# Order of TensorE's small matmuls in a linear-attention and expert kernel: first scores ahead of the states' products, quarter tiles within chunks, transpositions and one projection moved

## Chip, cores and metric

One core of one Trainium2 chip runs the whole program in one launch. The metric is device time in microseconds; the kernel before is given by the median of three runs. One execution of it was recorded by the profiler, and all rows below are from that one.

## The reference, cut to what matters

The input is 8 sequences of 512 tokens with 128 features. Each sequence passes a linear attention of 16 heads of 64 features, worked on as 8 pairs of heads, then a first residual, a norm and a small feed-forward part; all tokens together then pass a mixture of 8 experts of which each token takes two.

```
Q, K = elu(x @ Wq) + 1, elu(x @ Wk) + 1;  V = x @ Wv        # x is the first norm's output
S = cumsum(K_t V_t^T), z = cumsum(K_t)                      # over the tokens of a sequence, per head
out = (Q S) / max(Q z, 1e-6);  x = x + out @ Wo
h = layernorm(x);  x = x + gelu(h @ Wf1) @ Wf2
x = layernorm(x_in + x);  then the experts, and a last layernorm
```

The running sum is computed by chunks of 128 tokens: inside a chunk as masked scores times values, across chunks as queries times the state that the chunks before it left.

## The kernel before

Every engine has its own list of instructions, written out by hand, which it works off in that order; engines meet through semaphores (`wait_ge`). The main loop runs over 8 sequences `b` and, in each, over 8 steps `p`, one for each pair of heads; `g = 8 b + p` counts the pairs. A step of TensorE, `step(b, p)` of `tensor`, holds for pair `g`: `scores` (keys times queries, into `banks_sc`), `keys_t` (three transpositions of the keys), then for pair `g + 1` the projections `q_proj` and `k_proj` (three matmuls of 512 columns each), `v_proj`, and for the pairs behind it `columns` and `across` (pair `g - 1`), `otr` (the transposition of pair `g - 1`'s output, into the second bank of `banks_sc`) and `wo_acc` (the output's projection, pair `g - 2`).

`columns` has two loops: L573 makes the states' increments, L580 the products within chunks (16 matmuls for a pair, each with 128 rows of keys and 64 columns of queries). `across`, L595, adds the products with the states (12 matmuls of 64 rows and 64 columns).

The first feed-forward part of sequence `b - 1` is spread over the steps of sequence `b`: its transposition `y_t` and residual (DVE, `residual1`, L1257) lie in step 2, the norm (`norm2`, L1232) and `h2_t` in step 3, its first layer (`ffn1`) at the end of step 3 and its Gelu (L929) at the head of ScalarE's step 4. The first norm of sequence `b + 1` is transposed in step 3 by `front_t` (L499), and ScalarE scales it (`front_scale`, L911).

ScalarE's list in a plain step is: copy of the transposed keys, two activations for q (L966, L968), two for k (L972, L974), copy of v, and `ot_high`, which copies the output of `otr` out of `banks_sc`. In half of the steps `ot_high` first saves it to `o_raw` and rounds it to `oT_hi` from there; in the others it rounds it straight out of the bank, and DVE's `ot_low` (L1216) reads the bank again, so that the bank is free only after DVE. DVE's list in a step is: states (L1386, L1388), `ot_low`, the part of the feed-forward work, `normalise` (L1372 to L1376), `mask` (L1361, it reads all scores), and the two `phi` (L1345), which finish q and k.

In odd chunks the tokens' halves stand in swapped order; `y_copy` on ScalarE puts them back with two copies.

Of the kernel before, what the change touches and what calls it, by code (L numbers as in the profile page):

```python
# [30 lines left out]
P = 128  # L31
# [33 lines left out]
def build(nc, x_d, ln1_g, ln1_b, wq_d, wk_d, wv_d, wo_d, ln2_g, ln2_b, wf1_d, wf2_d,  # L65
# [5 lines left out]
    with ExitStack() as ctx:  # L71
# [227 lines left out]

        def saved(g):  # L300

            return (g + 1) % PAIRS in (7, 0, 1, 4) and g + 1 < B * PAIRS

        def saves(g):

# [151 lines left out]
        def _(pe):  # L457
# [45 lines left out]

            def otr(g):
                pe.wait_ge(o_sb, g + 1)
                turn(bkF, lambda c: on[:, c, :]).then_inc(ot_mm, 1)

            def wo_acc(g):
                p = g % PAIRS
# [53 lines left out]

            HEADS = [slice(h * DH, (h + 1) * DH) for h in range(2)]

            def columns(g):

                b, p = g // PAIRS, g % PAIRS
                pe.wait_ge(kt_sb, g + 1)
                pe.wait_ge(v_sb, 2 * CH * b + (CH if p < PAIRS // 2 else 2 * CH))  # L570
                for c in range(CH - 1):
                    for h, hs in enumerate(HEADS):
                        mm = pe.matmul(bkC[hs, blk(c, DV1)], ktok[:, c, hs],  # L573
                                       va[:, c, 2 * p + h, :], start=True, stop=True)
                mm.then_inc(u_mm, 1)
                pe.wait_ge(a_msk, g + 1)
                for c in range(CH):
                    for h in range(2):
                        for rows in HEADS:
                            pe.matmul((bkG, bkH)[h][rows, blk(c, DV1)], am[h][:, c, rows],  # L580
                                      va[:, c, 2 * p + h, :], start=(c == 0), stop=False)

            def across(g):

                cur = g % 2
                for c in range(1, CH):
                    if c < CH - 1:
                        pe.wait_ge(s_part, 2 * g + c)
                    else:
                        pe.wait_ge(s_sb, g + 1)  # L590
                    if c == 2 and g + 1 < B * PAIRS:
                        pe.wait_ge(v_sb, min(CH + g + 1, 2 * CH * B))
                    for n, rows in enumerate(HEADS):
                        for h, hs in enumerate(HEADS):
                            mm = pe.matmul((bkG, bkH)[h][rows, blk(c, DV1)], qT[cur][hs, blk(2 * c + n, DH)],  # L595
                                           state[hs, c - 1, :], start=False, stop=(c == CH - 1))
                mm.then_inc(o_mm, 1)

            def scores(g):
                def part(c, n, queries):  # L600
                    at = slice(c * P + queries.start, c * P + queries.stop)
                    for h, hs in enumerate(HEADS):
                        mm = pe.matmul((bkE, bkF)[h][HEADS[n], at], kT[g % 2][hs, blk(2 * c + n, DH)],  # L603
                                       qT[g % 2][hs, at], start=True, stop=True)
                    return mm

                for c in range(0, CH, 2):
                    part(c, 0, slice(0, P))
                    part(c + 1, 1, slice(0, P))
                    part(c, 1, HIGH)  # L610
                    mm = part(c + 1, 0, LOW)
                mm.then_inc(sc_mm, 1)

            def keys_t(g):
                for c in range(CH - 1):
# [23 lines left out]
            def step(b, p):  # L639
# [3 lines left out]
                npar, np_ = (g + 1) // PAIRS % 2, (g + 1) % PAIRS  # L643
                if g > 0:
                    columns(g - 1)
                    if p == 2 and not first:
                        a_free(g - 1)
                        y_t(b - 1, bkA)
                    if p == 3 and not last:
                        b_free(g - 1)  # L650
                        front_t(b + 1)
                    across(g - 1)

                if g == 0:
                    pe.wait_ge(k_phi, 1)
                if g > 1 and saved(g - 2):
                    pe.wait_ge(ot_raw, saves(g - 2))
                elif g > 1:
                    pe.wait_ge(ot_lo, g - 1)
                if p == 4 and not first:  # L660
                    pe.wait_ge(gelu_sb, b * NF)
                scores(g)
                if g == 0:
                    v_proj(0, 0, CH - 1, bkY)
                if p == 0 and b > 1:
                    pe.wait_ge(cnt_sb, b)
                if p != 3:
                    keys_t(g)

                if not first:  # L670
                    if p == 3:
# [5 lines left out]
                if p == 1 and g > 1:  # L677
                    wo_acc(g - 2)
                if nxt:
                    a_read = {2: [(x1_sb, b)], 5: [(y2_sb, b)], 7: [(lg_sb, b)]}.get(p, [])  # L680
                    for what, count in a_read:
                        if not first:
                            pe.wait_ge(what, count)
                    if g == 0:
                        pe.wait_ge(wlo, 4)
                    q_proj(npar, np_)
                if p in (5, 6):
                    wo_acc(g - 2)
                if nxt:
                    if p == 3 and not last:  # L690
# [7 lines left out]
                    k_proj(npar, np_)  # L698
                if g == 2:
                    pe.wait_ge(wof_lo, 1)  # L700
                if g > 1 and p not in (1, 5, 6):
                    wo_acc(g - 2)
                if p == 3:
                    if not first:
                        pe.wait_ge(h232_sb, b)
                    keys_t(g)
# [14 lines left out]
                if not first:  # L721
                    if p == 3:
                        a_free(g)
                        ffn1(b - 1, 0, bkA)
                        b_free(g)
                        ffn1(b - 1, 1, bkB)
                        pe.wait_ge(v_sb, CH + g + 1)
                        ffn1(b - 1, 2, bkE)
                        pe.wait_ge(ot_lo, g)
                        ffn1(b - 1, 3, bkF)  # L730
                    if p == 4:
                        a_free(g)
                        ffn2(b - 1, bkA)
                    if p == 6:
                        a_free(g)
                        gate(b - 1, bkA)
                    if p == 7 and not last:
                        pe.wait_ge(kt_sb, g + 1)
                        ranks(b - 1, bkC[:, (CH - 1) * P:CH * P])
# [155 lines left out]
        def _(act):  # L895
# [2 lines left out]

            def y_copy(b):
                act.wait_ge(wo_mm, PAIRS * (b + 1))  # L900
                to, at = (a.rearrange("p (c m j) -> p c m j", m=2, j=P) for a in (colT, bkY[:, :]))
                copy(to[:, :, 0, :], at[:, :, 0, :])
                to, at = (a[:, :, 1, :].rearrange("p c (m j) -> p c m j", m=2) for a in (to, at))
                copy(to, at[:, :, ::-1, :]).then_inc(yT_sb, 1)

            def front_scale(b, reuse):

# [297 lines left out]
        def _(dve):  # L1205
# [192 lines left out]
            def step(b, p):  # L1398
# [9 lines left out]
                if not first:  # L1408
                    if p == 0 and b > 1:
                        place(b - 2, bkC[:, (CH - 1) * P:CH * P])  # L1410
                    if p == 2:
                        residual1(b - 1, bkA)
                    if p == 3:
                        norm2(b - 1)
                    if p == 4:
# [5 lines left out]
                if g > 0:  # L1421
                    normalise(g - 1)
                mask(g)
                if last:
                    if p == 0:
                        plan_full_tiles()
# [545 lines left out]
```

## Time and profile before

| what | value |
|---|---|
| median of 3 runs | 670.93 us (670.41 to 671.26) |
| the profiled execution's own time | 669.67 us |
| its span | 667.9 us |
| TensorE busy | 647.3 us, 97% |
| VectorE (DVE) busy | 529.4 us, 79% |
| ScalarE (ACT) busy | 446.4 us, 67% |

The attention's 64 steps fill about the first 500 us of the span, the experts' tiles the rest. A step is read from the start of its first L573 to the start of the next step's. Matmuls overlap in the array, so the distance from one group's start to the next group's start says what a group costs, not the length in its row.

### The profile page before, as it was taken

To read this page: it belongs to the slowest core of one execution; us is meant where nothing else is said; L and a number is where in the kernel's file an instruction comes from. 1 tells how busy PE (TensorE), PEld (TensorE's weight loads), DVE (VectorE), ACT (ScalarE), POOL (GpSimd) and SP (SyncE) were. 2 spreads that over 40 slices of the span, in tenths; PEclk is the share of its full clock that TensorE was granted. 3 is DMA by queue.
4 is the path that set the end of the run, shared out by engine and by line. 5 is a ranking of instruction groups with operands and counts; after the bars stand their busy time and mean duration, and the time that the engine had idled before them with its cause. 6 is when DMAs were issued, how large, how long until landed. Compare 5 with 4: busy or idle time off the path is not lost.

```text
span 667.9 us, 23411 instructions
## 1 busy us (share of the span) xinstructions
PE 647.3 (97%) x9380; PEld 552.2 (83%) x9380; DVE 529.4 (79%) x1568; ACT 446.4 (67%) x888; POOL 250.3 (37%) x285
## 2 busy tenths in 40 slices
PE   7999999999999999999999999999989999999995
PEld 6788878888888888788888888887779999999983
DVE  6877888887898788888878987888888788566684
ACT  5766685679557766866785577577646666666656
POOL 6400014135114312340352143123305767766675
PEclk9999999999999999999999999999999999999999
DMA  7440010011101000100111010001041234354446
GB/s 221 147 89 2 3 34 18 18 35 34 33 12 58 18 19 19 50 18 18 34 35 34 12 38 6 18 20 34 2 114 35 74 102 130 105 152 137 148 147 193
DMA packets 46956, 40.30 MB, mean 60 GB/s; under 512 B 9153, under 2 KB 41537, under 8 KB 46849
## 3 DMA queue, kind: packets, MB, share of 16 engines
q1 hardware_dynamic: 37264, 25.78, 14.1%
q0 software_dynamic: 4784, 10.39, 4.6%
q10 hardware_dynamic: 4800, 2.62, 1.4%
q8 instruction: 76, 1.25, 0.8%
q14 instruction: 32, 0.25, 0.1%
HBM read 23.12 MB, written 15.66 MB: 58 GB/s over the span
## 4 chain that ended last, share of the span: by engine, by line
PE 70%; DVE 15%; ACT 9%; issue 2%; DMA 1%; POOL 1%; DVEq 0%; SPq 0%; ACTq 0%; POOLq 0%
PE banks_o L786 9%; PE banks_sc L603 5%; PE banks_o L580 5%; PE bank_u L616 4%; PE banks_o L595 3%; PE bank_q L460 3%; PE bank_q L464 3%; PE bank_q L461 3%; DVE work L1345 3%; PE bank_u L573 3%; PE bank_k L460 2%; PE banks_sc L474 2%; ACT work L974 2%; PE banks_sc L460 2%; PE bank_k L464 2%
## 5 line engine op out<-in xcount | busy, mean ns | idle before, releaser
L1804 POOL DMA_INDIRECT routed_rows<-routed,slot x64 | 63.1, 985 | 139.6 <-DVE slot L1341 104.7
L897 ACT ACTIVATE work<-bank_u 128x384 f32<-128x384 f32 x64 | 31.4, 491 | 71.9 <-PE bank_u L616 71.6
L1361 DVE TENSOR_TENSOR work<-banks_sc,causal 128x1024 f32<-128x1024 f32 x64 | 77.7, 1215 | 0.0
L786 PE MATMUL banks_o<-w,work 128*128 x624 | 76.2, 276 | 0.1
L786 PEld LDWEIGHTS banks_o<-w,work 128*128 128x128 f32 x624 | 73.0, 192 | 0.5 <-issue 0.3
L580 PE MATMUL banks_o<-v_aug,work 128*64 128x65 f32 x2048 | 70.7, 222 | 0.0
L580 PEld LDWEIGHTS banks_o<-v_aug,work 128*64 128x64 f32 x2048 | 65.3, 138 | 0.0
L1345 DVE SCALAR_TENSOR_TENSOR work<-bank_k,work 128x512 f32<-128x512 f32 x64 | 44.1, 689 | 21.0 <-ACT work L974 21.0
L1345 DVE SCALAR_TENSOR_TENSOR work<-bank_q,work 128x512 f32<-128x512 f32 x64 | 43.9, 686 | 18.8 <-ACT work L968 18.4
L603 PE MATMUL banks_sc<-work 64*64 64x128 f32 (+1 forms) x2048 | 55.4, 246 | 3.3 <-DVE oT_lo L1216 2.5
L1794 POOL TENSOR_TENSOR gT_lo<-work,gT_hi 128x512 fp32r<-128x512 f32 x28 | 37.2, 1348 | 50.4 <-DVE gT_hi L1275 50.4
L603 PEld LDWEIGHTS banks_sc<-work 64*64 64x64 f32 x2048 | 49.0, 134 | 6.0 <-DVE oT_lo L1216 3.9
L1907 POOL DMA_INDIRECT expert_results<-work,xg_more x40 | 40.6, 1016 | 19.2 <-issue 10.4
L966 ACT ACTIVATE work<-bank_q 128x512 f32<-128x512 f32 x64 | 38.4, 599 | 14.1 <-PE bank_q L464 13.7
L1907 POOL DMA_INDIRECT expert_results<-work x38 | 38.5, 1013 | 21.4 <-ACT work L1106 13.7
L1376 DVE TENSOR_TENSOR work<-banks_o,rden 128x512 f32<-128x512 f32 x64 | 44.3, 692 | 2.2
L968 ACT ACTIVATE work<-work 128x512 f32<-128x512 f32 x64 | 40.5, 633 | 2.0
L974 ACT ACTIVATE work<-work 128x512 f32<-128x512 f32 x64 | 40.4, 631 | 2.0
L1772 POOL TENSOR_SCALAR ve<-mv 128x4 f32<-128x4 f32 x24 | 4.7, 194 | 96.9 <-DVE mv L1226 96.6
L595 PE MATMUL banks_o<-state,work 64*64 64x65 f32 x1536 | 38.2, 227 | 1.3 <-DVE state L1386 1.3
L972 ACT ACTIVATE work<-bank_k 128x512 f32<-128x512 f32 x64 | 37.4, 584 | 3.1 <-PE bank_k L464 2.8
L474 PEld LDWEIGHTS banks_sc<-ident,work 128*128 128x128 f32 x256 | 31.9, 141 | 8.5
(336 smaller groups left out, 1825.9 us busy)
## 6 DMA issues: line engine op xcount, KB each, us to landing
work<-in_L_attn_x SPq DMA_DIRECT2D x16, 256.0 KB, 3.1
xg_more<-routed_rows SPq DMA_DIRECT2D x20, 132.0 KB, 2.3
work<-routed_rows SPq DMA_DIRECT2D x19, 132.0 KB, 2.3
stage<-in_L_ffn_w SPq DMA_DIRECT2D x8, 256.0 KB, 2.7
moe_input<-routed SPq DMA_DIRECT2D x8, 256.0 KB, 2.2
work<-moe_input ACTq DMA_DIRECT2D x8, 256.0 KB
v_aug<-expert_results SPq DMA_DIRECT2D x4, 512.0 KB, 6.3
out<-work SPq DMA_DIRECT2D x6, 256.0 KB, 4.3
```

What stands on the lines that cost most here:

```text
L460: pe.matmul(out, w[0][:, wcols], m[0][:, mcols], start=first, stop=False)
L474: mm = pe.transpose(out[:, blk(c)], src(c), ident[:, :])
L580: pe.matmul((bkG, bkH)[h][rows, blk(c, DV1)], am[h][:, c, rows], va[:, c, 2 * p + h, :], start=(c == 0), stop=False)
L595: mm = pe.matmul((bkG, bkH)[h][rows, blk(c, DV1)], qT[cur][hs, blk(2 * c + n, DH)], state[hs, c - 1, :], start=False, stop=(c == CH - 1))
L603: mm = pe.matmul((bkE, bkF)[h][HEADS[n], at], kT[g % 2][hs, blk(2 * c + n, DH)], qT[g % 2][hs, at], start=True, stop=True)
L786: mm = pe.matmul(Y[t % 2][:, blk(k)], hTe[t % 2][:, f, blk(k)], w2[:, bass.ds(e[t] * F + f * D, D)], start=(f == 0), stop=(f == NF - 1))
L974: act.activation(e_k, e_k, ACT.Exp, scale=-1.0).then_inc(k_exp, 1)
L1345: return dve.scalar_tensor_tensor(out=out, in0=pre[:, :], scalar=0.0, in1=e, op0=ALU.max, op1=ALU.add)
L1361: dve.tensor_tensor(am_all.rearrange("p (x m) s -> p x (m s)", m=2), sc_banks.rearrange("p (x s) -> p x s", s=2 * P), causal[:, :, :].rear ...
L1376: dve.tensor_tensor(on.rearrange("p c (h j) -> p h c j", h=2), o4[:, :, :, 0:DH], rden[:, :].rearrange("p (h c) -> p h c", h=2).unsqueeze( ...
L1804: pool.indirect_dma_start(rows_d, bass.IndirectOffsetOnAxis(slot[:, k, c:c + 1], 0), routed[:, c, k, :], None).then_inc(sct, 16)
L1907: pool.indirect_dma_start(res_d, bass.IndirectOffsetOnAxis(xg[n][:, k, D:D + 1].bitcast(U32), 0), yw[t % YRING][:, k, :], None).then_inc(r ...
```

## The change

What it does, part by part:

- `scores` is split: the first two chunks' scores are issued ahead of `across`, the others behind it. The waits for the keys, for v's copy and for the bank (`ot_raw`) now stand ahead of all of them, and `across` no longer waits for v.
- The output of `otr` is saved to `o_raw` in every step but the last one, not in half of them.
- Of the 16 products within chunks 12 keep their 128 rows; 4 shrink to the 64 rows of keys that are not masked. `landing` says in which half of a bank a half chunk's output comes to lie, so that neighbours in the order use different quarters of the array. `otr` writes chunks 2 and 3 with their halves swapped back, and `y_copy` is one plain copy.
- `y_t` (step 2) and `front_t` (step 3) move from the place between `columns` and `across` to the place behind the keys' transposition, or behind the scores where step 3 transposes the keys later.
- In step 2 of all sequences but the first, `q_proj` moves behind `k_proj` and `wo_acc`; DVE's `residual1` moves behind `mask`. In step 3 `wo_acc` goes ahead of `k_proj`.

```diff
         def saved(g):
-            return (g + 1) % PAIRS in (7, 0, 1, 4) and g + 1 < B * PAIRS
+            return g + 1 < B * PAIRS
...
             def otr(g):
                 pe.wait_ge(o_sb, g + 1)
-                turn(bkF, lambda c: on[:, c, :]).then_inc(ot_mm, 1)
+                for c in range(CH):
+                    at = bkF[:, blk(c)].rearrange("p (m j) -> p m j", m=2)
+                    mm = pe.transpose(at if c < CH // 2 else at[:, ::-1, :], on[:, c, :], ident[:, :])
+                mm.then_inc(ot_mm, 1)
...
+            def landing(c, n):
+                return HEADS[c // 2 if n == c % 2 else 1 - c // 2]
...
                 pe.wait_ge(a_msk, g + 1)
+                for cs in ((0, 2), (1, 3)):
+                    for h in range(2):
+                        for c in cs:
+                            pe.matmul((bkG, bkH)[h][landing(c, 1 - c % 2), blk(c, DV1)], am[h][:, c, HEADS[1 - c % 2]],
+                                      va[:, c, 2 * p + h, :], start=(cs == (0, 2)), stop=False)
+                for c in (0, 2, 1, 3):
+                    h = 1 - c % 2
+                    pe.matmul((bkG, bkH)[h][landing(c, c % 2), blk(c, DV1)], am[h][:, c, HEADS[c % 2]],
+                              va[:, c, 2 * p + h, :], start=False, stop=False)
                 for c in range(CH):
-                    for h in range(2):
-                        for rows in HEADS:
-                            pe.matmul((bkG, bkH)[h][rows, blk(c, DV1)], am[h][:, c, rows],
-                                      va[:, c, 2 * p + h, :], start=(c == 0), stop=False)
+                    h = c % 2
+                    pe.matmul((bkG, bkH)[h][landing(c, c % 2), blk(c, DV1)], am[h][HEADS[h], c, HEADS[h]],
+                              va[HEADS[h], c, 2 * p + h, :], start=False, stop=False)
...
                 if g > 0:
                     columns(g - 1)
-                    if p == 2 and not first:
-                        a_free(g - 1)
-                        y_t(b - 1, bkA)
-                    if p == 3 and not last:
-                        b_free(g - 1)
-                        front_t(b + 1)
-                    across(g - 1)
...
+                pe.wait_ge(k_phi, g + 1)
+                if g > 0:
+                    pe.wait_ge(v_sb, min(CH + g, 2 * CH * B))
+                if g > 1:
                     pe.wait_ge(ot_raw, saves(g - 2))
                 if p == 4 and not first:
                     pe.wait_ge(gelu_sb, b * NF)
-                scores(g)
+                if g > 0:
+                    scores(g, (0,))
+                    across(g - 1)
+                    scores(g, (2,))
...
                 if p != 3:
                     keys_t(g)
+                if p == 2 and not first:
+                    y_t(b - 1, bkA)
+                if p == 3 and not last:
+                    front_t(b + 1)
...
+                if p == 2 and not first:
+                    pe.wait_ge(x1_sb, b)
+                    q_proj(npar, np_)
...
             def y_copy(b):
                 act.wait_ge(wo_mm, PAIRS * (b + 1))
-                to, at = (a.rearrange("p (c m j) -> p c m j", m=2, j=P) for a in (colT, bkY[:, :]))
-                copy(to[:, :, 0, :], at[:, :, 0, :])
-                to, at = (a[:, :, 1, :].rearrange("p c (m j) -> p c m j", m=2) for a in (to, at))
-                copy(to, at[:, :, ::-1, :]).then_inc(yT_sb, 1)
+                copy(colT, bkY[:, :]).then_inc(yT_sb, 1)
...
-                    if p == 2:
-                        residual1(b - 1, bkA)
...
                 mask(g)
+                if p == 2 and not first:
+                    residual1(b - 1, bkA)
```

TensorE's list in step 2 of sequence 3, from the products within chunks to v's projection. Before (`bank_q<-ident` is `y_t`, `bank_u<-ident` the keys' transposition, `bank_y` is `wo_acc`):

```order
L580 MATMUL banks_o<-v_aug,work 64x65 x15
L474 MATMUL bank_q<-ident,work 128x128 [waits yT_sb,q_phi]
...
L595 MATMUL banks_o<-state,work 64x65 [waits s_sb]
...
L603 MATMUL banks_sc<-work 64x128 [waits ot_raw]
...
L616 MATMUL bank_u<-ident,work 128x128 x3
L460 MATMUL bank_q<-hT_hi,wq_hi 128x512 [waits x1_sb]
...
L460 MATMUL bank_k<-hT_hi,wk_hi 128x512
...
L460 MATMUL bank_y<-oT_hi,wo_hi 128x512 [waits yT_sb,ot_lo]
...
L486 MATMUL banks_sc<-wv_hi,hT_hi 128x512 [waits a_msk]
```

The same step in the changed kernel, where L598 are the four products of 64 rows, L611 is `across`, L619 `scores`, L633 the keys' transposition:

```order
L598 MATMUL banks_o<-v_aug,work 64x65 x4
L619 MATMUL banks_sc<-work 64x128 [waits ot_raw,v_sb,k_phi]
...
L611 MATMUL banks_o<-state,work 64x65 [waits s_sb]
...
L619 MATMUL banks_sc<-work 64x128 x4
...
L633 MATMUL bank_u<-ident,work 128x128 x3
L474 MATMUL bank_q<-ident,work 128x128 [waits yT_sb]
...
L460 MATMUL bank_k<-hT_hi,wk_hi 128x512
...
L460 MATMUL bank_y<-oT_hi,wo_hi 128x512 [waits yT_sb,ot_lo]
...
L460 MATMUL bank_q<-hT_hi,wq_hi 128x512 [waits x1_sb]
...
L486 MATMUL banks_sc<-wv_hi,hT_hi 128x512 [waits a_msk]
```

`y_t` went from ahead of `across` to behind the keys, and q's projection from ahead of k's to the place right ahead of v's; the first scores' waits now stand ahead of `across` too.

DVE's list in the same step, in the changed kernel (L1235 is `ot_low`, L1391 to L1395 `normalise`, L1380 `mask`, L1276 `residual1`, L1240 the norm's statistics):

```order
L1235 TENSOR_TENSOR oT_lo<-o_raw,oT_hi 128x512 [waits ot_hi]
L1391 TENSOR_SCALAR den<-banks_o 128x8 [waits o_mm]
L1393 RECIPROCAL rden<-den 128x8 [waits o_den]
L1395 TENSOR_TENSOR work<-banks_o,rden 128x2x4x64 [waits o_den]
L1380 TENSOR_TENSOR work<-banks_sc,causal 128x1024 [waits sc_mm]
L1276 TENSOR_TENSOR work<-bank_q,work 128x512 [waits ld_xres,yt_mm]
L1240 BN_STATS stats<-work 128x6 [waits x1_sb]
```

Before, the residual (there L1257) stood directly behind `ot_low`; it moved behind four instructions. ScalarE's list keeps its order; a copy to `o_raw` is added ahead of the rounding to `oT_hi` in the steps that had none.

## Rows read from the trace of the kernel before

**Rows 1.** Part 1 of the page: busy time, share of the span, instructions.
```profile
PE 647.3 (97%) x9380; PEld 552.2 (83%) x9380; DVE 529.4 (79%) x1568; ACT 446.4 (67%) x888; POOL 250.3 (37%) x285
```

**Rows 2.** Waits of PE, longest in total: sum, times, longest.
```profile
PE banks_sc L603 <- DVE oT_lo L1216: 2.5, 10, 0.3
```

**Rows 3.** Timeline of PE, step 2 of sequence 3: start, length, instructions merged.
```profile
202.60 0.57 PE L573 MATMUL bank_u<-v_aug,work 128*64 128x65 f32 x12
203.00 1.10 PE L580 MATMUL banks_o<-v_aug,work 128*64 128x65 f32 x32
204.04 0.66 PE L474 MATMUL bank_q<-ident,work 128*128 128x128 f32 x4
204.62 0.58 PE L595 MATMUL banks_o<-state,work 64*64 64x65 f32 x24
205.02 0.85 PE L603 MATMUL banks_sc<-work 64*64 64x128 f32 x32
205.80 0.55 PE L616 MATMUL bank_u<-ident,work 128*128 128x128 f32 x3
206.30 0.50 PE L460 MATMUL bank_q<-hT_hi,wq_hi 128*128 128x512 f32 x1
...
207.10 0.40 PE L460 MATMUL bank_k<-hT_hi,wk_hi 128*128 128x512 f32 x1
...
207.80 0.40 PE L460 MATMUL bank_y<-oT_hi,wo_hi 128*128 128x512 f32 x1
...
209.27 0.60 PE L474 MATMUL banks_sc<-ident,work 128*128 128x128 f32 x4
```

**Rows 4.** Timeline of PE: starts of steps 3 and 4, front_t, start of step 5.
```profile
209.80 0.57 PE L573 MATMUL bank_u<-v_aug,work 128*64 128x65 f32 x12
...
211.24 0.66 PE L499 MATMUL bank_k<-ident,work 128*128 128x128 f32 x4
...
220.57 0.57 PE L573 MATMUL bank_u<-v_aug,work 128*64 128x65 f32 x12
...
229.70 0.57 PE L573 MATMUL bank_u<-v_aug,work 128*64 128x65 f32 x12
```

**Rows 5.** Timeline of PEld (weight loads), step 2: products within chunks, and across.
```profile
202.95 1.02 PEld L580 LDWEIGHTS banks_o<-v_aug,work 128*64 128x64 f32 x32
...
204.62 0.44 PEld L595 LDWEIGHTS banks_o<-state,work 64*64 64x64 f32 x24 [0.17 <-DVE state L1388]
```

**Rows 6.** Timeline of ACT, step 2 and its neighbours; in brackets idle time and its releaser.
```profile
203.67 0.59 ACT L897 ACTIVATE o_raw<-banks_sc 128x512 f32<-128x512 f32 x1
204.29 0.63 ACT L897 ACTIVATE oT_hi<-o_raw 128x512 fp32r<-128x512 f32 x1
...
207.30 0.60 ACT L966 ACTIVATE work<-bank_q 128x512 f32<-128x512 f32 x1 [0.42 <-PE bank_q L464]
...
210.10 0.59 ACT L897 ACTIVATE oT_hi<-banks_sc 128x512 fp32r<-128x512 f32 x1
```

**Rows 7.** Timeline of DVE, step 2 and the norm in step 3.
```profile
204.95 0.69 DVE L1216 TENSOR_TENSOR oT_lo<-o_raw,oT_hi 128x512 fp32r<-128x512 f32 x1 [0.29 <-ACT oT_hi L897]
205.56 0.69 DVE L1257 TENSOR_TENSOR work<-bank_q,work 128x512 f32<-128x512 f32 x1
206.16 0.16 DVE L1372 TENSOR_SCALAR den<-banks_o 128x8 f32<-128x8 f32 x1
...
207.20 1.21 DVE L1361 TENSOR_TENSOR work<-banks_sc,causal 128x1024 f32<-128x1024 f32 x1
...
212.02 1.11 DVE L1232 TENSOR_SCALAR work<-work,mv,rstd 128x128 f32<-128x128 f32 x4
```

**Rows 8.** Timeline of ACT from front_scale in step 3 to the last Gelu in step 4.
```profile
211.93 0.78 ACT L911 ACTIVATE work<-bank_k,cols 128x512 f32<-128x512 f32 x1 [0.72 <-PE bank_k L499]
...
213.87 0.78 ACT L920 ACTIVATE work<-bank_u,cols 128x512 f32<-128x512 f32 x1 [0.50 <-PE bank_u L474]
...
221.14 1.10 ACT L929 ACTIVATE work<-banks_sc 128x512 f32<-128x512 f32 x2
```

More of the change, by code:

```diff
@@ L590, in across, with scores @@
                         pe.wait_ge(s_sb, g + 1)
-                    if c == 2 and g + 1 < B * PAIRS:
-                        pe.wait_ge(v_sb, min(CH + g + 1, 2 * CH * B))
-                    for n, rows in enumerate(HEADS):
+                    for n in range(2):
                         for h, hs in enumerate(HEADS):
-                            mm = pe.matmul((bkG, bkH)[h][rows, blk(c, DV1)], qT[cur][hs, blk(2 * c + n, DH)],
+                            mm = pe.matmul((bkG, bkH)[h][landing(c, n), blk(c, DV1)], qT[cur][hs, blk(2 * c + n, DH)],
                                            state[hs, c - 1, :], start=False, stop=(c == CH - 1))
                 mm.then_inc(o_mm, 1)
-            def scores(g):
+            def scores(g, pairs):
                 def part(c, n, queries):
@@ L605, in part @@
                     return mm
-                for c in range(0, CH, 2):
+                for c in pairs:
                     part(c, 0, slice(0, P))
@@ L611, in scores @@
                     mm = part(c + 1, 0, LOW)
-                mm.then_inc(sc_mm, 1)
+                if pairs[-1] == CH - 2:
+                    mm.then_inc(sc_mm, 1)
             def keys_t(g):
@@ L645, in step @@
                     columns(g - 1)
-                    if p == 2 and not first:
-                        a_free(g - 1)
-                        y_t(b - 1, bkA)
-                    if p == 3 and not last:
-                        b_free(g - 1)
-                        front_t(b + 1)
-                    across(g - 1)
-                if g == 0:
-                    pe.wait_ge(k_phi, 1)
-                if g > 1 and saved(g - 2):
+                pe.wait_ge(k_phi, g + 1)
+                if g > 0:
+                    pe.wait_ge(v_sb, min(CH + g, 2 * CH * B))
+                if g > 1:
                     pe.wait_ge(ot_raw, saves(g - 2))
-                elif g > 1:
-                    pe.wait_ge(ot_lo, g - 1)
                 if p == 4 and not first:
                     pe.wait_ge(gelu_sb, b * NF)
-                scores(g)
+                if g > 0:
+                    scores(g, (0,))
+                    across(g - 1)
+                    scores(g, (2,))
+                else:
+                    scores(g, (0, 2))
                 if g == 0:
@@ L679, in step @@
                 if nxt:
[L680 removed]
+                    a_read = {5: [(y2_sb, b)], 7: [(lg_sb, b)]}.get(p, [])
                     for what, count in a_read:
@@ L685, in step @@
                         pe.wait_ge(wlo, 4)
-                    q_proj(npar, np_)
-                if p in (5, 6):
+                    if p != 2 or first:
+                        q_proj(npar, np_)
+                if p in (5, 6) or (p == 3 and g > 2):
                     wo_acc(g - 2)
@@ L700, in step @@
                     pe.wait_ge(wof_lo, 1)
-                if g > 1 and p not in (1, 5, 6):
+                if g > 1 and p not in (1, 3, 5, 6):
                     wo_acc(g - 2)
+                if p == 2 and not first:
+                    pe.wait_ge(x1_sb, b)
+                    q_proj(npar, np_)
                 if p == 3:
@@ L728, in step @@
                         ffn1(b - 1, 2, bkE)
-                        pe.wait_ge(ot_lo, g)
+                        pe.wait_ge(ot_raw, saves(g - 1))
                         ffn1(b - 1, 3, bkF)
```

## The prediction

> **What bounds the kernel now.** The busy times come first: TensorE is busy for 97% of the span, ScalarE for 67% [rows 1]. That alone would say that whatever lightens TensorE or takes a wait from it is gained. The list of waits says how little waiting there is to take: the largest single entry of the main loop is the first score's wait for DVE's low half of the output, 2.5 us in all [rows 2]. The timeline of one step says why ScalarE and DVE still matter. Their work on a pair begins when TensorE delivers a projection and has to be back a fixed number of TensorE's groups later, so I read for each place that the change touches when the needed copy is ready, and compare it with the moment at which TensorE now asks for it. Times below are counted from the start of a step's first L573.
>
> In step 2 the groups of TensorE start at 202.60, 203.00, 204.04, 204.62, 205.02 and 205.80 [rows 3]: the states' increments take 0.40, the products within chunks 1.04, `y_t` 0.58, `across` 0.40, the scores 0.78. The steps 2, 3 and 4 last 7.20, 10.77 and 9.13 us (202.60, 209.80, 220.57, 229.70) [rows 3, 4].
>
> **The products within chunks.** 16 matmuls take 1.04, 0.065 each; 12 of `across`, in quarter tiles, take 0.40, 0.033 each [rows 3]. Four of the 16 become quarter tiles in four different quarters: 12 x 0.065 + 4 x 0.033 = 0.91, a gain of 0.13 a step. The bounds are nothing (if the four run like the others) and 0.13; I take 0.13, because the new four have the shape and the alternation of `across`. In the rows of weight loads, 32 loads of 128 rows and 64 columns take 1.02 us, 32 ns each, and 24 loads of 64 rows and 64 columns take 0.44 us, 18 ns each [rows 5]: quarter tiles load side by side. The Trainium skill (TensorE: Matmul & The Clock Gate, "LDWEIGHTS (loading the stationary operand)") says that a load's time goes by its columns and not by its rows. By that, the four would still load in 32 ns and, since loads here take as long as the matmuls, the gain would be nothing; I follow the rows. On the sum it decides little, as comes out below.
>
> **The first scores come earlier, and what they wait for does not.** TensorE now wants them at 0.40 + 0.91 = 1.31 after the step's start; before it was 1.84 in a plain step (0.40 + 1.04 + 0.40) and 2.42 in step 2. What they need is the bank, which ScalarE frees by its copy to `o_raw`. In step 2 that copy ends at 203.67 + 0.59 = 204.26, 1.66 after the start [rows 6]. TensorE starts 0.05 after a release (the residual ends at 206.25, q's projection starts at 206.30 [rows 3, 7]), so at 1.71: a wait of 0.40 where there was none. `across`, which was ready, now stands behind the waiting scores. First half 0.39 (of 0.78), `across` 0.40, second half 0.39: the scores end at 2.89.
>
> **Step 2.** Behind them come the keys and `y_t`. The four transpositions of `otr` take 0.53 (209.27 to 209.80 [rows 3, 4]), 0.13 each, so seven take 0.93: 3.82. k's projection takes 0.80 (as q's, 206.30 to 207.10, which also starts fresh), `wo_acc` 0.70 (as k's, 207.10 to 207.80): TensorE wants q's at 5.32. It needs the residual, now behind the mask. On DVE `oT_lo` starts at 204.95, 2.35, and the next instruction 0.61 later; `normalise` takes 1.04 to the mask (206.16 to 207.20), the mask 1.21 [rows 7]. So the mask ends at 2.35 + 0.61 + 1.04 + 1.21 = 5.21, the residual (0.69) at about 5.82 if it overlaps the mask's end as neighbours do here (about 0.08), and q's projection starts at 5.87, a wait of 0.55. It takes 0.80, v's 0.70, `otr` 0.53: the step ends at 7.90 against 7.20, **+0.70**. The quarter tiles and the cheaper place of `y_t` (0.53 against 0.58) are in this sum and lost in the waits.
>
> **Step 3.** ScalarE starts on q 1.00 after that projection starts (206.30, 207.30), and it works on q ahead of k, although k's projection is now long done. From there to the end of the copy that frees the bank is 3.39 (207.30 to 210.10 + 0.59) [rows 6]. q's projection at 5.87 of step 2 therefore puts the copy's end at 10.26, 2.36 after step 3's start. TensorE wants the first scores at 1.31 and gets them at 2.41. Halves and `across` end at 3.59, then comes `front_t`. Before, it started at 211.24 and ScalarE scaled its output from 211.93, 0.69 later, at 2.13 [rows 4, 8]; now at 3.59 + 0.69 = 4.28.
>
> `oT_hi` is made behind the copy, 0.66 after its end (204.29 + 0.63 against 204.26 [rows 6]), at 3.02. `oT_lo` starts on DVE at 3.05 and `norm2` 0.61 later, 1.11 long [rows 7]: 4.77, so `h2_t` starts at 4.82, where it started at 3.38 (norm2's end at 213.13 and 0.05). Behind it the step holds the same work, with `wo_acc` and k's projection exchanged; 10.77 - 3.38 = 7.39 gives an end at 12.21, **+1.44**.
>
> **Step 4.** ScalarE works from `front_scale` to the last Gelu without a pause but one: 211.93 to 222.24 is 10.31 with one wait of 0.50 for `h2_t` [rows 8]. The wait goes: the output of `h2_t` comes at 4.82 + 0.69 = 5.51, and ScalarE is only then through with its two instructions ahead, which take 1.44 (211.93 to 213.87 less the wait): 4.28 + 1.44 = 5.72. The added copy to `o_raw` costs 0.62 (203.67 to 204.29 [rows 6]). So 10.31 - 0.50 + 0.62 = 10.43, and the last Gelu ends at 14.71, 2.50 in step 4. The scores need its banks and start at 2.55 (wanted at 1.31); they end at 2.55 + 0.39 + 0.40 + 0.39 = 3.73, where they ended at 1.84 + 0.78 = 2.62: **+1.11**, with nothing behind that I see absorb it.
>
> **The other steps.** In steps 5 to 7, 0 and 1 the quarter tiles can give 0.13 each, 0.65 in all; that is the lower end. `across` ends 0.39 - 0.13 = 0.26 later than before, and with it `normalise`, the mask and in step 5 the residual behind it, for which k's projection waits; in step 6 `norm3` stands behind an `oT_lo` that now comes a copy (0.62) later. Both on the path would make 0.26 + 0.62 = 0.88, the upper end. The removed wait for `oT_lo` lies in steps 6 and 7, but behind it the same chain ends the wait. I take +0.30, nearer the middle.
>
> **Sum.** 0.70 + 1.44 + 1.11 + 0.30 = 3.55 us a sequence. Sequences 1 to 7 have this pattern: 24.9. Sequence 0 has no feed-forward work in its steps and gains about 6 x 0.13 = 0.8. So +24.1: 669.67 of the profiled execution becomes 693.8, and since that execution lies 1.26 below the median of the runs shown, **695.0 us**. Without the quarter tiles' gain the sum would move by its share in sequence 0 and one plain step of each sequence, 0.8 + 7 x 0.13 = 1.7. The extra copy in the steps with slack, the plain `y_copy` and `otr`'s swapped output (the same form as `front_t`, whose 0.58 equals that of `y_t`) cost nothing in this sum: ScalarE's free third and the waits above cover them; uncovered, a copy costs 0.62. The loads that SyncE issues behind `front_t` and behind the residual move with them by about 2 us and are used only in the next sequence.
>
> **Rivals.** *Faster (0.06).* All copies come in time. Then 0.13 in 63 steps, 0.05 at each of 14 moved transpositions and the 2.5 of [rows 2] are gained, 8.2 + 0.7 + 2.5 = 11.4: 659.5. It turns on the copy to `o_raw` ending by 1.31 in the steps 2 and 3; the row of step 2 says 1.66 and speaks against it. *No change (0.03)*: the steps 2 to 4 lose only what the others gain, 671; for that the waits of 0.40, 1.10 and 1.24 would all have to be near nothing. *ScalarE catches up (0.14)*: it has a gap in step 4, so that the Gelu's delay is not passed on; without the 1.11 it is 695.0 - 7.8 = 687. *The copies add up (0.10)*: in the steps 5 and 6 too the added copy is on the path, with 0.62 + 0.62 more for 0.30 in each sequence, 7 x 0.94 = 6.6: 702. *The quarter tiles do not run side by side (0.12)*: 695.0 + 1.7 = 696.7. It is the case in which that part of the change does nothing. The Trainium skill's rule on loads (as above) would have it so; the 18 ns of [rows 5] speak against it. The forecast itself has 0.55.
>
> **Range and chances.** 682 to 703 takes in all but the first two rivals and the ends of +0.30 (-0.65 gives 688, +0.88 gives 699). 0.2%, 1.3 us, is about what a measurement of this kernel can tell from no change: faster 0.06, same 0.03, slower 0.91.
>
> **What would show it.** In the changed profile: the first scores (L619) of steps 2 and 3 waiting for ScalarE's `o_raw`, those of step 4 for the Gelu; q's projection of step 2 waiting for the residual; `front_scale` starting some 4.3 after step 3's start; lengths of about 7.9, 12.2 and 10.2 for steps 2, 3 and 4 and 6.2 for step 1; the products within chunks at 0.91. The prediction is wrong if ScalarE's copy ends before the first scores are wanted, or if step 3's end does not move with `h2_t`.

## The result and the profile after

The changed kernel took 697.17 us (median of 4 runs, 695.99 to 699.04) against 670.75 us of the kernel before on the same chip: ratio 1.040, interval 1.0387 to 1.0412, slower by 4%. 695.0 was forecast. In a second group of runs it took 696.47 us, ratio 1.038. The profiled execution has a span of 695.6 us against 667.9, 27.7 more.

Part 1 of the page of the changed kernel, which answers to [rows 1]:

```profile
PE 643.3 (92%) x9380; PEld 546.2 (79%) x9380; DVE 534.4 (77%) x1568; ACT 466.3 (67%) x912; POOL 251.5 (36%) x285
```

TensorE is busy for 4 us less and the kernel is 27.7 us longer: TensorE's idle time went from 20.6 to 52.3 us. ScalarE has 24 more instructions, the added copies. Who was waited for stands in the list of waits of PE (sum, times, longest), of which [rows 2] was the largest of the main loop before:

```profile
PE banks_sc L619 <- ACT o_raw L919: 8.5, 14, 1.0
PE banks_sc L619 <- ACT work L948: 6.5, 7, 0.9
PE bank_k L474 <- DVE routed L1251: 4.0, 7, 0.6
PE bank_u L474 <- DVE work L1251: 4.0, 7, 1.1
PE bank_q L460 <- DVE work L1276: 3.5, 7, 0.5
```

14 waits for the saved output are the first scores of steps 2 and 3 in seven sequences, 7 for L948 (Gelu) those of step 4, 7 for L1276 (the first residual) are q's projection of step 2. The entry of [rows 2] is gone. The same step of the same sequence, TensorE's timeline, answers to [rows 3, 4]:

```profile
210.30 0.57 PE L581 MATMUL bank_u<-v_aug,work 128*64 128x65 f32 x12
...
212.10 0.56 PE L619 MATMUL banks_sc<-work 64*64 64x128 f32 x16 [0.26 <-ACT o_raw L919]
...
216.17 0.50 PE L460 MATMUL bank_q<-hT_hi,wq_hi 128*128 128x512 f32 x1 [0.49 <-DVE work L1276]
...
218.19 0.57 PE L581 MATMUL bank_u<-v_aug,work 128*64 128x65 f32 x12
...
220.68 0.56 PE L619 MATMUL banks_sc<-work 64*64 64x128 f32 x16 [0.95 <-ACT o_raw L919]
...
221.86 0.66 PE L499 MATMUL bank_k<-ident,work 128*128 128x128 f32 x4
...
223.01 0.66 PE L474 MATMUL bank_u<-ident,work 128*128 128x128 f32 x4 [0.49 <-DVE work L1251]
...
230.54 0.57 PE L581 MATMUL bank_u<-v_aug,work 128*64 128x65 f32 x12
...
233.02 0.56 PE L619 MATMUL banks_sc<-work 64*64 64x128 f32 x16 [0.93 <-ACT work L948]
...
240.68 0.57 PE L581 MATMUL bank_u<-v_aug,work 128*64 128x65 f32 x12
```

Counted from each step's start, the first scores of steps 2, 3 and 4 begin at 1.80, 2.49 and 2.48, all behind ScalarE, and the steps take 7.89, 12.35 and 10.14 us. ScalarE in the same stretch, which answers to [rows 6, 8]:

```profile
211.37 0.59 ACT L919 ACTIVATE o_raw<-banks_sc 128x512 f32<-128x512 f32 x1
...
217.16 0.60 ACT L985 ACTIVATE work<-bank_q 128x512 f32<-128x512 f32 x1 [2.80 <-PE bank_q L464]
217.79 0.63 ACT L987 ACTIVATE work<-work 128x512 f32<-128x512 f32 x1
218.32 0.58 ACT L991 ACTIVATE work<-bank_k 128x512 f32<-128x512 f32 x1
...
219.95 0.59 ACT L919 ACTIVATE o_raw<-banks_sc 128x512 f32<-128x512 f32 x1
...
222.56 0.78 ACT L930 ACTIVATE work<-bank_k,cols 128x512 f32<-128x512 f32 x1 [0.83 <-PE bank_k L499]
...
231.78 1.09 ACT L948 ACTIVATE work<-banks_sc 128x512 f32<-128x512 f32 x2
```

ScalarE stands idle for 2.80 us for q although k's projection was finished long before (its work on k, L991, comes after q's in the list); then it works without a pause until the saved output of 219.95, for which TensorE waits. These rows show why step 3 starts late; that the order is the cause is tested below, by the run with k ahead of q.

### The profile page after: what moved, and what is told of

Same layout as the page of the kernel before. It is cut to its first block, busy times and chain, and to the rows that moved or that the text cites. A ratio compares the mean times of both kernels' runs of the same rounds, so it can differ in the third digit from the quotient of the medians.

```text
span 695.6 us, 23421 instructions
## 1 busy us (share of the span) xinstructions
PE 643.3 (92%) x9380; PEld 546.2 (79%) x9380; DVE 534.4 (77%) x1568; ACT 466.3 (67%) x912; POOL 251.5 (36%) x285
## 4 chain that ended last, share of the span: by engine, by line
PE 46%; ACT 26%; DVE 19%; issue 4%; DMA 2%; POOL 2%; DVEq 1%; SPq 0%; ACTq 0%; POOLq 0%
PE banks_o L808 9%; DVE work L1380 5%; PE banks_sc L619 3%; ACT work L993 3%; ACT work L991 3%; DVE oT_lo L1235 3%; ACT oT_hi L919 3%; ACT work L987 3%; ACT o_raw L919 3%; ACT v_aug L919 2%; ACT work L985 2%; PE bank_q L460 2%; ACT work L948 2%; PE banks_o L611 2%; PE bank_q L464 2%
## 5 line engine op out<-in xcount | busy, mean ns | idle before, releaser
L619 PE MATMUL banks_sc<-work 64*64 64x128 f32 (+1 forms) x2048 | 67.9, 246 | 16.8 <-ACT o_raw L919 8.5
L1380 DVE TENSOR_TENSOR work<-banks_sc,causal 128x1024 f32<-128x1024 f32 x64 | 77.7, 1214 | 0.0
L619 PEld LDWEIGHTS banks_sc<-work 64*64 64x64 f32 x2048 | 56.5, 133 | 19.8 <-DVE work L1364 10.8
L1364 DVE SCALAR_TENSOR_TENSOR work<-bank_k,work 128x512 f32<-128x512 f32 x64 | 44.2, 690 | 24.1 <-ACT work L993 24.0
L1235 DVE TENSOR_TENSOR oT_lo<-o_raw,oT_hi 128x512 fp32r<-128x512 f32 x63 | 43.4, 690 | 12.5 <-ACT oT_hi L919 11.7
L1395 DVE TENSOR_TENSOR work<-banks_o,rden 128x512 f32<-128x512 f32 x64 | 44.3, 692 | 2.2
L991 ACT ACTIVATE work<-bank_k 128x512 f32<-128x512 f32 x64 | 37.4, 585 | 5.5 <-PE bank_k L464 5.1
L919 ACT ACTIVATE oT_hi<-o_raw 128x512 fp32r<-128x512 f32 x63 | 39.8, 631 | 2.0
L588 PE MATMUL banks_o<-v_aug,work 128*64 128x65 f32 x1024 | 40.8, 221 | 0.0
L1633 DVE TENSOR_SCALAR work<-banks_sc,b_cols 128x256 f32<-128x256 f32 x78 | 34.1, 478 | 6.0 <-issue 4.1
L581 PEld LDWEIGHTS bank_u<-v_aug,work 128*64 128x64 f32 x768 | 27.6, 137 | 13.9 <-issue 11.3
```

The lines of the kernel that those rows point to most:

```text
L919: return act.activation(out, src, ACT.Copy)
L991: act.activation(e_k, bkB[:, :], ACT.Relu, scale=-1.0).then_inc(k_relu, 1)
L1235: return dve.tensor_tensor(out, whole, f32(high), ALU.subtract)
L1364: return dve.scalar_tensor_tensor(out=out, in0=pre[:, :], scalar=0.0, in1=e, op0=ALU.max, op1=ALU.add)
L1380: dve.tensor_tensor(am_all.rearrange("p (x m) s -> p x (m s)", m=2), sc_banks.rearrange("p (x s) -> p x s", s=2 * P), causal[:, :, :].rear ...
```

## Experiments

Two theories stood against each other. **W**: the loss is waits behind ScalarE's and VectorE's chains, as the forecast had it. **T**: the loss is in TensorE's own list (new tile shapes, split groups). "Length of a step" below is the median over six sequences, from start to start in each timeline; the sum over the eight steps is 61.5 before and 65.3 in the changed kernel.

**The changed kernel again**, as yardstick.

> The changed kernel once more, as the yardstick of this group of runs. Both theories: 697 us (696 to 698.5), 1.040 of the kernel before. Theory W (the loss is waits behind ScalarE's and VectorE's chains) and theory T (the loss is in TensorE's own list: new tile shapes, split groups, more changes of tile shape) do not differ here.

Measured: 696.47 us, ratio 1.038 (1.0368 to 1.0397).

**Quarter tiles alone** on the kernel before: `landing`, the products in `columns`, `otr` and `y_copy` are as in the change, and `across` keeps its place and waits.

```diff
-                    for n, rows in enumerate(HEADS):
+                    for n in range(2):
                         for h, hs in enumerate(HEADS):
-                            mm = pe.matmul((bkG, bkH)[h][rows, blk(c, DV1)], qT[cur][hs, blk(2 * c + n, DH)],
+                            mm = pe.matmul((bkG, bkH)[h][landing(c, n), blk(c, DV1)], qT[cur][hs, blk(2 * c + n, DH)],
```

> The kernel before with the products within chunks alone changed (four quarter tiles, landing, otr's swapped output, the plain copy of y); order and waits as before. Theory W: the groups of TensorE get 0.10 to 0.13 us shorter a step, which shows only in the steps that TensorE bounds (step 1, and the steps of sequence 0; part of step 5): 2 to 3 us less, 668.3 us, ratio 0.9965 (0.994 to 0.999). Theory T: the change of shape inside the group costs what it gains or more: 670.7 us or above, ratio 1.000 or more.

Measured: 668.99 us, ratio 0.9974 (0.9965 to 0.9983). Step 1 fell from 6.31 to 6.20 and step 5 from 7.03 to 6.91; the six others did not move. The new shapes are a gain, and only where TensorE is the bound: T falls for this part.

**All but the quarter tiles.**

```diff
-                    pe.matmul((bkG, bkH)[h][landing(c, c % 2), blk(c, DV1)], am[h][HEADS[h], c, HEADS[h]],
-                              va[HEADS[h], c, 2 * p + h, :], start=False, stop=False)
+                    pe.matmul((bkG, bkH)[h][landing(c, c % 2), blk(c, DV1)], am[h][:, c, HEADS[h]],
+                              va[:, c, 2 * p + h, :], start=False, stop=False)
```

> The changed kernel with the last four products within chunks back at 128 rows of keys. Theory W: 1 to 2 us more than the changed kernel of this group, 698.5 us, since most steps of the changed kernel wait for ScalarE or VectorE and do not see TensorE's 0.07 to 0.13 us. Theory T: clearly less than the changed kernel, by 5 us or more, since the new shapes are the loss.

Measured: 700.3 us (697.75 to 701.1), ratio 1.0437 (1.0419 to 1.0454), 3.8 above the changed kernel of its group. T asked for less time, so its sign is wrong again; but W's 1 to 2 was too small. Steps 1 and 5 grew by 0.16 and 0.18, which is 2.3 in seven sequences (in step 1 of sequence 3 the products take 1.09, where the changed kernel has 0.97). In sequence 0 steps 3 to 7 are longer by 0.75 together. What is left of the 3.8 lies within the spread of the runs.

**y's transposition, the residual and q's projection in place.**

```diff
                     columns(g - 1)
+                    if p == 2 and not first:
+                        a_free(g - 1)
+                        y_t(b - 1, bkA)
...
-                    if p != 2 or first:
-                        q_proj(npar, np_)
+                    q_proj(npar, np_)
...
+                    if p == 2:
+                        residual1(b - 1, bkA)
```

q's projection stands ahead of k's again, and on VectorE the residual ahead of `normalise` and `mask`.

> The changed kernel with y's transposition, the first residual and q's projection of step 2 back in their old places. Theory W (waits behind ScalarE's chain): step 2 falls from 7.9 to about 7.2 us and step 3 from 12.4 to about 11.2, since ScalarE starts on q some 2 us earlier; step 4 stays near 10.2. 1.8 us a sequence, 12.7 in all: 684.5 us, ratio 1.020 (1.015 to 1.026). Theory T (the loss is in TensorE's list, by splits and tile shapes): two changes of tile shape come back, 0 to 2 us more than the changed kernel, 697 to 699 us.

Measured: 682.08 us, ratio 1.0172 (1.0155 to 1.0189). Step 2 is 7.20, step 3 11.18, step 4 10.14. This one move, of three parts, is 14.4 to 15.1 of the 26 us.

**All scores behind across.**

```diff
                 if g > 0:
                     columns(g - 1)
+                    across(g - 1)
...
-                if g > 0:
-                    scores(g, (0,))
-                    across(g - 1)
-                    scores(g, (2,))
-                else:
-                    scores(g, (0, 2))
+                scores(g, (0, 2))
```

> The changed kernel with all scores behind the states' products, waits with them. Theory W: they are wanted 0.4 us later, the wait for the last Gelu in step 4 and the residual in step 5 shrink by about 0.4 us each, step 3 keeps its length since the saved output is still late there: 0.7 us a sequence, 5 in all: 692 us, ratio 1.032 (1.027 to 1.037). Theory T: if splitting the scores were the loss, most of the 26 us would go: 675 us or less.

Measured: 692.4 us, ratio 1.0334 (1.0316 to 1.0351). Step 4 fell to 9.79 and step 5 to 6.91, step 3 kept 12.46: as W said, step by step. T's 675 is out.

**k ahead of q on ScalarE and VectorE in step 2**, with TensorE's list untouched but for one wait.

```diff
-                if nxt:
-                    q_exps(g + 1)
+                if p == 2 and not first:
+                    k_exps(g + 1)
+                    q_exps(g + 1)
+                elif nxt:
+                    q_exps(g + 1)
```

`k_phis` and `q_phis` on VectorE are exchanged likewise.

> The changed kernel, TensorE's list untouched but for one wait: in step 2 ScalarE and VectorE work on k ahead of q, the order in which TensorE now delivers them. Theory W: the saved output comes 1.2 us earlier, the first scores of step 3 no longer wait 1 us for it, step 3 falls from 12.4 to about 11.2 us: 1.1 us a sequence, 7.8 in all, 689.4 us, ratio 1.028 (1.023 to 1.034). Theory T: TensorE's list is the same, so the time is: 697 us.

Measured: 688.04 us, ratio 1.0274 (1.0254 to 1.0294). This is the run that decides between the theories, since TensorE does the same in the same order. ScalarE's timeline in step 2 to 3 (its step 3 starts at 214.84):

```profile
211.65 0.60 ACT L992 ACTIVATE work<-bank_k 128x512 f32<-128x512 f32 x1 [0.65 <-PE bank_k L464]
212.28 0.63 ACT L994 ACTIVATE work<-work 128x512 f32<-128x512 f32 x1
213.81 0.60 ACT L986 ACTIVATE work<-bank_q 128x512 f32<-128x512 f32 x1 [0.90 <-PE bank_q L464]
...
215.46 0.59 ACT L920 ACTIVATE o_raw<-banks_sc 128x512 f32<-128x512 f32 x1
```

The gap of 2.80 holds k's work now, the saved output ends at 216.05, 1.21 after the step's start where it was 2.35, and TensorE's first scores follow the products without a wait:

```profile
216.04 0.35 PE L598 MATMUL banks_o<-v_aug,work 64*64 64x65 f32 x8
216.20 0.55 PE L619 MATMUL banks_sc<-work 64*64 64x128 f32 x16
```

Step 3 fell from 12.38 to 11.22. The old order, left in place on ScalarE and VectorE, cost 8.4 to 9.1 us, of which 7 x 1.15 = 8.1 are step 3's.

**The output saved in half of the steps.**

```diff
-            return g + 1 < B * PAIRS
+            return (g + 1) % PAIRS in (7, 0, 1, 4) and g + 1 < B * PAIRS
...
-                if g > 1:
+                if g > 1 and saved(g - 2):
                     pe.wait_ge(ot_raw, saves(g - 2))
+                elif g > 1:
+                    pe.wait_ge(ot_lo, g - 1)
```

> The changed kernel with the output saved to o_raw in half of the steps, as before; in the others the bank is free only after VectorE's low half. Theory W: the early first scores then wait for VectorE in steps 3, 6 and 7 (0.2 to 1.0 us each), the Gelus come 0.6 us earlier in step 4; net 0 to 1.1 us more a sequence: 701 us, ratio 1.045 (1.038 to 1.052). The rival that the 24 added copies of 0.62 us are themselves the loss: up to 15 us less, 682 us.

Measured: 707.85 us, ratio 1.0561 (1.0534 to 1.0587), outside my range. The sign is W's and the rival is out: inside the change the added copies save 11 us. The size was off because I capped the wait in step 3 at 1.0; the list of waits shows 2.0:

```profile
PE banks_sc L619 <- DVE oT_lo L1237: 26.2, 24, 2.0
```

With q late, the rounding and VectorE's low half both come behind it; step 3 grew to 13.95 and step 4 fell only to 9.48. Part of step 3's growth is TensorE's clock. In four of the six sequences the granted clock of step 3 is 0.88 and the step takes 13.92 to 14.45; in the two at 1.00 it takes 13.36 and 13.38 behind the same wait. In sequence 1 the wait of 1.96 ends at 92.09, and from 92.58 to 95.58 the granted clock is 0.50, the lower of its two levels (1.2 and 2.4 GHz). That makes about 2.9 of the 11 us in this execution.

**The first norm's transposition in place.**

```diff
                     columns(g - 1)
+                    if p == 3 and not last:
+                        b_free(g - 1)
+                        front_t(b + 1)
```

> The changed kernel with the first norm's transposition of step 3 back between the columns and the first scores. Theory W: ScalarE can scale it earlier, but its next instruction waits for the second norm's transposition, which hangs on VectorE's low half and the late saved output; step 3 is 0.1 to 0.3 us shorter: 1 to 2 us less than the changed kernel, 695.5 us, ratio 1.037 (1.034 to 1.040). The rival that the late first norm is what delays the Gelus, as my sum of steps 3 and 4 also would allow (it starts 2.15 us later): 5 us less or more, 692 us.

Measured: 694.8 us, ratio 1.0368 (1.0354 to 1.0383), 1.7 to 2.4 below the changed kernel: step 3 is 12.22, 0.16 shorter. TensorE, and ScalarE behind it, then wait longer for `h2_t`, which hangs on the norm behind VectorE's late low half, 6.1 us in all where it was 4.0:

```profile
PE bank_u L474 <- DVE work L1252: 6.1, 7, 1.1
```

**Both in place: q and y, and the scores whole**: the two diffs above together.

> The changed kernel with both of the early experiments' edits: y's transposition, residual and q's projection in place, all scores behind the states' products. Left of the change: the quarter tiles, the output saved in every step, the first norm behind the scores, step 3's exchange. Theory W: steps 2 and 3 as with q in place, 0.4 us less in steps 4 and 5: 0.5 us a sequence less than q in place alone, 678.5 us, ratio 1.012 (1.008 to 1.016).

Measured: 679.44 us, ratio 1.0139 (1.0122 to 1.0157).

**The same, with the output saved in half.**

> As the kernel with q in place and scores whole, but the output saved in half of the steps as before. Left of the change: quarter tiles, the first norm behind the scores, step 3's exchange. Theory W: the added copy no longer stands ahead of the Gelus in step 4 (0.6 us), steps 6 and 7 lose 0.2 and 0.1 us; step 3 waits up to 0.5 us longer for VectorE: 0.3 to 0.9 us a sequence less, 674.5 us, ratio 1.006 (1.002 to 1.010).

Measured: 677.53 us, ratio 1.0107 (1.0092 to 1.0123); I had expected 674.5 and a range up to 1.010. Step 4 fell to 9.13, as before the change, but step 3 stands at 11.98 against 10.77 of the quarter tiles alone: the first norm's transposition behind the scores and the exchange in step 3 alone cost 1.2 us in each of the sequences 1 to 6, and 8.5 in the whole run (677.5 against 669.0), where putting that transposition back into the whole change had given 0.16. Sequence 7 tells the two parts from each other: it has the exchange and no first norm left to transpose, and its step 3 kept 10.97 (10.98). So the 1.2 hangs on the transposition. ScalarE stands idle for it, then comes late to what follows in its list, and the first layer waits for the second norm's low half:

```profile
216.65 0.78 ACT L925 ACTIVATE work<-bank_k,cols 128x512 f32<-128x512 f32 x1 [2.57 <-PE bank_k L499]
...
221.38 0.47 PE L460 MATMUL bank_q<-h2T_hi,wf_hi 128*128 128x512 f32 x1 [0.77 <-DVE h2T_lo L1230]
```

In the whole change this delay lies behind the later one of `h2_t`, as long as the saved output is late.

**Less saving, on the quarter tiles alone.**

```diff
-            return (g + 1) % PAIRS in (7, 0, 1, 4) and g + 1 < B * PAIRS
+            return (g + 1) % PAIRS in (7, 0, 4) and g + 1 < B * PAIRS
```

> The quarter tiles alone on the kernel before, and the output of pair 0 no longer saved to o_raw, so that in step 1 ScalarE's copy (0.62 us) falls away ahead of the rounding. Theory W: DVE's low half, the residual and q's projection of step 2 come up to 0.4 us earlier, but the bank is free only after DVE's low half; 0 to 3 us less than the quarter tiles alone: 666.5 us, ratio 0.994 (0.990 to 0.998). Theory T says nothing of this edit; by it the time is that of the quarter tiles alone.

Measured: 668.42 us, ratio 0.9972 (0.996 to 0.9984): the same as the quarter tiles alone within the intervals. Step 3 fell by 0.13 and step 2 grew by 0.05.

**A faster version: quarter tiles, another choice of saved outputs, and the norms ahead of VectorE's low half in steps 3 and 6.**

```diff
+            return (g + 1) % PAIRS in (7, 0, 4, 5, 2) and g + 1 < B * PAIRS
...
-                if g > 1 and p != 4:
+                if g > 1 and p not in (3, 4, 6):
                     ot_low(g - 2)
...
+                if g > 1 and p in (3, 6):
+                    ot_low(g - 2)
```

The added call stands behind `norm2` and `norm3`.

> A try for a faster version: the quarter tiles on the kernel before; the output saved for pairs 1, 3, 4, 6, 7, so that the scores of steps 3 and 6 wait for ScalarE's copy and not for VectorE; and VectorE does the norms of steps 3 and 6 ahead of the low half. Theory W: step 6 loses its wait of 0.42 for the low half and step 3 its 0.24 for the second norm, 0.3 to 0.6 us a sequence: 665.5 us, ratio 0.993 (0.989 to 0.997). Against it: the added copies come ahead of other work of ScalarE; if that is on the path, 670 us.

Measured: 664.09 us (663.86 to 664.75), ratio 0.9909 (0.9894 to 0.9924), faster than both kernels. Step 6 fell from 7.73 to 7.28 and step 3 from 10.77 to 10.62. Steps 2 and 3 (7.25 and 10.62) stand where the run with less saving had them (7.25 and 10.64), so what is new is step 6; there the saved output and the norm's place changed together, and no run separates them. The wait of [rows 2] shrank from 2.5 to 0.5, the last entry of the scores' line:

```profile
L621 PE MATMUL banks_sc<-work 64*64 64x128 f32 (+1 forms) x2048 | 55.5, 246 | 2.6 <-DVE work L1360 0.8 <-DVE oT_lo L1231 0.5
```

Put one upon the other, the parts give a path from the kernel before to the change: quarter tiles -1.5 (669.0), first norm's transposition and step 3's exchange +8.5 (677.5), output saved always +1.9 (679.4), first scores ahead of `across` +2.6 (682.1), y, residual and q moved +14.4 to 15.1 (696.5 to 697.2). The kernel before lies between 670.2 and 670.7 in the groups that these runs come from, so a share is known to about half a microsecond. In another order the shares would be others: taken out of the whole, the saving is worth -11, the scores' split +4 to 5.

## Why the prediction was right

Its mechanism, the waits behind ScalarE, is what the run with k ahead of q shows, and its sum came out 0.3% low. Of the loss itself, 24.1 forecast against 26.4 measured, it is 9% short, and some of the nearness is luck, since terms that were too large and too small stand side by side. Step by step, in the prediction's own terms:

- **Products within chunks**, 0.91 forecast. In step 1 of sequence 3, where nothing waits, they take 0.97:

```profile
204.50 0.64 PE L588 MATMUL banks_o<-v_aug,work 128*64 128x65 f32 x16
204.97 0.40 PE L594 MATMUL banks_o<-v_aug,work 128*64 128x65 f32 x8
205.30 0.34 PE L598 MATMUL banks_o<-v_aug,work 64*64 64x65 f32 x8
205.47 0.51 PE L619 MATMUL banks_sc<-work 64*64 64x128 f32 x16
```

  The four quarter tiles take 0.17 (0.042 each, not 0.033) and the four before them 0.33, 0.08 each where the first eight take 0.06. The term was mis-sized: the group gained 0.07, not 0.13. The step gained 0.11 all the same, because `across` became 0.05 shorter (0.35 for 0.40). The records of single matmuls in this step show why both numbers missed: products of 128 rows start 0.058 apart, but 0.15 to 0.16 lies between the last of them and the first quarter tile, and this pause of about 0.1 is there in both kernels (197.57 to 197.72 before, 205.14 to 205.30 after). So 1.04 / 16 = 0.065 had spread the pause over the products; the pause did not go away with four of them, it moved from the end of the group to its middle. The Trainium skill (TensorEngine Tiling (Array Packing), "Key Properties") says that a change of tiling mode drains the engine; the pause at the change of shape agrees with it. The rival in which the quarter tiles gain nothing, at 696.7, fell although the total lay near it: alone they gained 1.5 us. The Trainium skill's rule that a load goes by its columns (TensorE: Matmul & The Clock Gate, "LDWEIGHTS (loading the stationary operand)") does not describe these small tiles: by it the four would have kept the pace of the eight, and they came 0.042 apart where those stand 0.058 apart.
- **First scores in step 2** at 1.71, measured 1.80; the copy ended at 1.66 as forecast, and TensorE started 0.14 after it, not 0.05.
- **Step 2** +0.70: q's projection at 5.87 forecast and measured; 7.89 against 7.90. VectorE's mask started at 4.00 and the residual ended at 5.81.
- **Step 3** +1.44, measured +1.61 in the median: the copy ended at 2.35 (2.36 forecast), `h2_t` started at 4.82 (4.82). What was mis-sized is the sentence "behind it the step holds the same work": 7.53 instead of 7.39, since the first layer now also waits for the late second norm's low half, whose row ends at 227.13, 0.15 ahead of the layer's start:

```profile
226.45 0.68 DVE L1235 TENSOR_TENSOR h2T_lo<-work,h2T_hi 128x512 fp32r<-128x512 f32 x1
...
227.28 0.48 PE L460 MATMUL bank_q<-h2T_hi,wf_hi 128*128 128x512 f32 x1
```

- **Step 4** +1.11, measured +1.02. The last Gelu ended 14.68 after step 3's start, 14.71 forecast. My reason for it was half right: `front_scale` came at 4.37 (4.28 forecast), but the run with the transposition in place shows that its lateness alone moves 0.16 us; `h2_t`'s lateness would have done the same. The sum has both and could not tell them from each other.
- **The other steps**, +0.30 chosen between -0.65 and +0.88: measured +0.52 (steps 5, 6, 7, 0, 1: +0.21, +0.25, +0.17, 0, -0.11). Mis-sized by 0.22 a sequence, 1.5 us; the choice between the bounds had no row behind it. In sequence 3 of the changed kernel k's projection in step 5 waits 0.32 for the residual (L1298) and step 6 waits 0.59 for the norm (`routed`, L1251), as the upper end had it; step 7, which I had not priced, waits for the choice of experts on VectorE (L559, 2.9 us in all).
- **Sequences 0 and 7.** Sequence 0 was to gain 0.8. Its steps 1 to 7 went from 48.07 to 47.78: steps 6 and 7 gained 0.54 and 0.55, but step 3, put at a gain, lost 0.85, with a wait of 2.28 for ScalarE's copy at its end where it was 1.12. Sequence 7 was taken to be like the others, and its step 3 grew by 2.51 (13.49 for 10.98). About 1.1 of that is TensorE's clock: from 484.30, behind waits of 0.95 and 1.07, to 487.73 the granted clock is 0.51, the lower of its two levels (1.2 and 2.4 GHz), and matmuls of 512 columns come 0.43 apart instead of 0.23. In the run with the first norm's transposition in place the same step had waits of 0.94 and 1.07, kept a clock of 1.00 and took 12.40. The sum has no term for this.
- **The rivals**: *ScalarE catches up* fell with the Gelu's wait of 0.93; *faster* fell with the copy at 1.66, *no change* with the waits of 0.26, 0.95 and 0.93 in steps 2 to 4. *The copies add up* fell in its form: in the change the copies save 11 us.

## What to carry to other kernels

An engine at 97% busy can still be paced by a chain on an engine at 67%: before moving its work, write down for each wait when the other engine's result is ready and when the new order asks for it. Where two results are delivered in a new order, give the consumer that order too: that alone was 9 of the 26 us here. And delays that lie behind one another do not add up, so the price of a part (0.16 us in the whole change and 1.2 in a smaller one, for the same transposition) holds only together with the rest.

## What the runs showed of the hardware

Four quarter tiles of 64 x 64 behind a group of 128 x 64 took 0.17 us, 0.042 each; twelve in a row took 0.40 directly behind products of 128 rows and 0.35 behind other quarter tiles, 0.033 and 0.029 each. Products of 128 rows came 0.058 apart, and a change from one shape to the other showed a pause of about 0.1 us, in both kernels. A pace that is read from a whole group holds such a pause.

Behind some waits of TensorE the granted clock lay for a while at the lower of its two levels (1.2 and 2.4 GHz), and behind equal waits in the same step of other executions it did not. Three cases cost 0.5 to 1.5 us each: step 3 of sequence 7 in the changed kernel (13.49 or 12.40), step 3 with the output saved in half (13.92 to 14.45, or 13.36), and step 4 of sequence 0, behind a wait of 2.28 for ScalarE, which took 7.75 at a granted clock of 0.78 when the changed kernel ran again and 6.21 at 1.00 in its first profile.
